# First layer's experts in units of three, three and two parts in place of four pairs

## The chip, the cores and the metric

One core of one Trainium2 chip runs the whole program. The metric is the device time of one launch in microseconds (us), as a median of several runs. A core has five engines that run independently and meet on semaphores: TensorE (PE, with its weight loads shown as PEld), VectorE (DVE), ScalarE (ACT), GpSimd (POOL) and SyncE (SP), which here only issues DMAs.

## The reference

The network has two layers on x of shape (4, 1024, 128), that is 4 batches of 1024 tokens. All four blocks are pre-norm with a residual:

```python
x = x + mamba(layernorm(x))        # selective scan: d_inner 256, 16 states, conv of 4 taps
x = x + moe_top2(layernorm(x))     # 8 experts, inner 336, gated by silu, two experts a token
x = x + linear_attention(layernorm(x))   # 16 heads of 8, decay scans of k and k*v, sigmoid gate
x = x + moe_top1(layernorm(x))     # 8 experts, inner 512, gelu, 256 rows kept per expert
```

The block that the change is about is the second line. Each token goes through its two best experts of eight, weighted by a softmax over the two:

```python
route = x @ router_w; w, sel = top_k(route, 2); w = softmax(w)
for e in range(8):
    h = x @ W1[e] + b1[e];  a, g = split(h)
    out += cw[:, e:e+1] * ((a * silu(g)) @ W2[e] + b2[e])
```

## The kernel before

The 4096 tokens are cut into 8 **parts** of 512 (`NB = 8`, `H = 512`), two to a batch (`PARTS = 2`), so that parts 0, 2, 4 and 6 begin a batch and carry no state in. Every engine runs through the same list of **steps** `t = 0 .. STEPS-1`, and in a step does whatever stages have their turn there; nothing but this list and the semaphores sets the order. `STEPS` is 257. A stage is written as a function of a part and of `k`, the number of steps since the stage began for that part.

- **The scan** (`inputs_of_scan` L547, `decays` L695, `scan` L1164, `output_of_scan` L1181, `outputs_of_scan` L562, `add_outputs` L907). Part `b` has steps `15 + 16 b` to `30 + 16 b`, one state of the 16 in each, so the scans take steps 15 to 142 without a gap. A step holds two 128x512 scans and one product on DVE, three products on POOL (L559 twice, L567 once), two exponentials on ACT (L707) and four accumulating matmuls on PE (L917). A part's inputs (convolution, dt) are made in the 15 steps before its scans.
- **The route** (`route` L1213), from 18 steps after a part's first scan: output product, residual, norm, router, top two. At its `k = 10` the second part of a batch also runs `slots_of_pairs` (L1268).
- **The first layer's experts**. The pairs (token, expert) of a batch are sorted by expert into tiles of 128 rows. An expert's rows begin on a tile border, so a batch needs up to `NTL = (2*1024 + 8*127) // 128 = 23` tiles, and that many always run: 4 x 23 = 92. In `experts` (L570) POOL scatters the normalised tokens `xn_f` with indirect DMAs into `token_scratch`, two a step in 8 steps. SP loads the tokens of 4 tiles at a time and for each tile its expert's weights (`load_weights` L422, 504 KB). PE runs one tile a step (`gate_up` L919, the lines L939 and L940); ACT takes the silu (`experts_silu` L788, line L795), DVE the product (`gated` L1298, line L1305, into `act_s`, a ring of `AR = 6`). Behind each group of 4 tiles PE makes the outputs (L1003, L1005), ACT copies them, SP stores them to `expert_scratch`. POOL gathers both rows of each token into `got` (L596, 8 DMAs a part), and DVE adds them to the residual (`combine` L1307, line L1316). `got` holds one part: the gather of a part waits for the `combine` of the part before.
- **Attention** (`attention` L1322 on DVE, L797 on ACT, L601 on POOL), 19 steps a part, and the **last layer's routing** (`moe` L1370, L826, `dispatch` L614), 11 steps, begun 22 steps after the attention.
- Behind the last step all engines run the **last layer's experts** from `dispatch_scratch`.

The turns before, in steps (batch: tiles; then its two gathers):

```
batch 0: scatter  60- 67, tiles  74- 96, gathers 102, 108    attention of parts 0, 1: 108, 124
batch 1: scatter  92- 99, tiles 106-128, gathers 134, 140    attention of parts 2, 3: 140, 156
batch 2: scatter 124-131, tiles 138-160, gathers 166, 172    attention of parts 4, 5: 172, 188
batch 3: scatter 156-163, tiles 170-192, gathers 198, 204    attention of parts 6, 7: 204, 215
```

The `combine` of a part is 5 steps behind its gather. ACT has to load another table whenever it goes between Exp/Ln and Silu/Tanh (`tables` L665, line L668). The side work of PE goes through two PSUM banks in the order of `side_fills` (L317).

Of the kernel before, what the change touches and what calls it, by code (L numbers as in the profile page):

```python
# [27 lines left out]
def build_program(nc, x, w_in, w_x, w_dt, w_out, cols, router, w1, b1, w2, b2, wqkv, wgate, wao,  # L28
# [23 lines left out]
    NTL = (2 * T + E * (TR - 1)) // TR  # L52
    GRP = 4
    NG = -(-NTL // GRP)
    MAXT = -(-T // TR)
    W1R, W2R, AR, BCR, UR = 4, 2 * GRP, GRP + 2, 6, 4
# [3 lines left out]
    SCAN0 = 15  # L60
    D_F, D_E, D_C, D_G = 18, 29, 93, 115
    TILE0 = 14
    TILE_AT = [TILE0 + p for p in range(NTL)]
    LOAD_AT = [TILE_AT[p - W1R] + 1 - (2 * N if p < W1R else 0) for p in range(NTL)]
    TOKENS_AT = [TILE_AT[GRP * g] for g in range(NG)]
    OUTS_AT = [TILE_AT[min(GRP * g + GRP, NTL) - 1] + 2 for g in range(NG)]
    GATHER_AT = [OUTS_AT[NG - 1] + 4, OUTS_AT[NG - 1] + 10]
    SOONER = 5
    LAST = 14

    def scan_at(b):
        return SCAN0 + N * b

    STEPS = scan_at(NB - 1) + D_G + LAST + 1

    xT_dram = nc.dram_tensor("bc_scratch", (NB, 2 * N, H), F32, kind="Internal").ap()
    xs_dram = [nc.dram_tensor(f"token_scratch{n}", (NTL * TR, D), F32, kind="Internal").ap() for n in range(2)]
    ys_dram = [nc.dram_tensor(f"expert_scratch{n}", (NTL * TR, D), F32, kind="Internal").ap() for n in range(2)]
# [3 lines left out]
    with ExitStack() as ctx:  # L82
# [44 lines left out]
        tile_no = sb("tile_no", [P, 3 * 8])  # L127
# [23 lines left out]
        xn_f = sb("xn_f", [P, PARTS, NT, D])  # L151
# [17 lines left out]
        x2n = sb("x2n", [P, NT, D])  # L169
# [22 lines left out]
        pair = sb("pair", [P, PARTS, 2, NT, E])  # L192
        pair_rank = sb("pair_rank", [P, PARTS, 2, NT, E])
# [3 lines left out]
        rk_f = sb("rk_f", [P, PARTS, NT, E])  # L197
        over = sb("over", [P, E, MAXT])
        ntile = sb("ntile", [P, 3, E])
        below = sb("below", [P, NTL, E])  # L200
        emap_f = sb("emap_f", [P, 2, NTL])
        emap = sb("emap", [P, 2, NTL], U32)
        sel = sb("sel", [BK, 2, NTL], BF16)
        slot_f = sb("slot_f", [P, PARTS, 2, NT])
        slot = sb("slot", [P, 2, PARTS, 2, NT], U32)
# [107 lines left out]
        def batches_at(t, begin):  # L313

            return [(i, t - scan_at(PARTS * i + PARTS - 1) - begin) for i in range(BATCH)]
# [1213 lines left out]
```

## Time and profile before

| | |
|---|---|
| device time, median of 3 runs | 1181.6 us (1179.06 to 1182.51) |
| the profiled execution's own time | 1178.96 us |
| its span, first to last instruction | 1177.2 us |
| PE busy | 861.5 us (73%) |
| DVE busy | 799.6 us (68%) |
| POOL busy | 710.9 us (60%) |
| ACT busy | 637.7 us (54%) |
| mean granted TensorE clock | 0.837 of 2.4 GHz |

The shares are means over stages that differ. To read them by stage one needs to know which step runs when. The scans do that up to step 142, since each step has exactly two (line L1178): the first scan of part 1 runs at 118.79 us, of part 2 at 193.06, part 3 at 276.93, part 4 at 372.99, part 5 at 475.00, part 6 at 576.31, part 7 at 696.20, and the last scan of part 7 at 811.28. Behind that, the silu of tile n (line L795) marks the step of that tile: tiles 52 to 69 (steps 143 to 160) run from 814.4 to 903.1 us, tiles 70 to 92 (steps 170 to 192) from 925.5 to 1009.1. The two `combine`s behind them (steps 203 and 209) run at 1031.15 and 1051.76, the attention of part 7 begins (step 215) at 1064.16, its last layer's routing (step 237) at 1105.65, and its `sidx`, the last result before the last layer's experts (step 245), is there at 1119.13.

### The profile page before, as it was taken

The page shows a single profiled execution, that of the slowest core. Times are in us where ns is not written, and L with a number is a line of the kernel's source. Part 1 is how long each engine was busy: PE and PEld are TensorE (multiplying, and loading weights), DVE is VectorE, ACT ScalarE, POOL GpSimd, SP SyncE. Part 2 cuts the span into 40 slices and gives each one's busy share as a digit, 9 for nine tenths or more (in the row PEclk, how much of TensorE's full clock was granted, in tenths as well). Part 3 has the DMA queues.
Part 4 walks back from the last instruction along what each step waited for, and adds up shares of the span by engine and source line. Part 5 has one row for each costly group of instructions (what it writes and reads, how often), then busy time and mean ns, then how long its engine had stood idle before and what let it go on. Part 6 is the DMA issues. An engine that isn't in the chain of part 4 may idle for free. (4 is left out here: it accounts for less than half of the span.)

```text
span 1177.2 us, 14533 instructions
## 1 busy us (share of the span) xinstructions
PE 861.5 (73%) x4024; PEld 563.0 (48%) x4024; DVE 799.6 (68%) x1741; ACT 637.7 (54%) x1007; POOL 710.9 (60%) x619
## 2 busy tenths in 40 slices
PE   4286786855788998778789977668868798725364
PEld 2032332421346766534557653345767788513254
DVE  5478979886867867677877787995635554656501
ACT  1467374572388889549668864244625364313331
POOL 3697878769866557987847587756106631443133
PEclk9698797986889999888889988678979799756577
DMA  9545434336434666745446555332666465100020
GB/s 283 113 123 127 125 105 123 98 98 178 115 112 119 202 185 192 214 119 149 118 137 177 150 172 184 94 94 81 203 203 200 135 173 168 54 24 12 20 69 27
DMA packets 135377, 155.26 MB, mean 132 GB/s; under 512 B 16070, under 2 KB 85823, under 8 KB 135169
## 3 DMA queue, kind: packets, MB, share of 16 engines
q1 hardware_dynamic: 128208, 138.83, 41.5%
q0 software_dynamic: 7088, 15.51, 4.1%
q8 instruction: 32, 0.52, 0.2%
q14 instruction: 49, 0.39, 0.1%
HBM read 134.35 MB, written 23.25 MB: 134 GB/s over the span
## 5 line engine op out<-in xcount | busy, mean ns | idle before, releaser
L559 POOL TENSOR_TENSOR ring<-chan,ring 128x512 f32<-128x512 f32 x256 | 322.8, 1279 | 167.8 <-DVE ps L1178 89.6
L917 PE MATMUL ps<-ring,consts_s 128*128 128x512 f32 x512 | 299.2, 716 | 83.1 <-POOL ring L567 82.9
L668 ACT ACT_TABLE_LOAD x175 | 224.5, 1283 | 57.4 <-PE ps L957 16.6
L707 ACT ACTIVATE ps<-chan,neg_a 128x512 f32<-128x512 f32 x256 | 175.7, 690 | 135.0 <-DVE ring L1186 66.4
L939 PE MATMUL ps<-xgT,w_s 128*112 128x128 f32 x1104 | 202.8, 310 | 49.1 <-DVE act_s L1305 25.4
L917 PEld LDWEIGHTS ps<-ring,consts_s 128*128 128x128 f32 x512 | 108.6, 228 | 214.3 <-POOL ring L567 110.7
L939 PEld LDWEIGHTS ps<-xgT,w_s 128*112 128x112 f32 x1104 | 168.1, 191 | 73.6 <-issue 31.5
L567 POOL TENSOR_TENSOR ring<-ring 128x512 f32<-128x512 f32 x128 | 164.7, 1287 | 0.4
L940 PE MATMUL ps<-sel,bias_s 72*112 72x128 bf16 x552 | 127.7, 231 | 0.0
L1178 DVE TENSOR_TENSOR_SCAN ring<-ps,carry,ring 128x512 f32<-128x512 f32 x64 | 81.9, 1280 | 65.1 <-ACT ps L707 35.9
L1178 DVE TENSOR_TENSOR_SCAN ring<-ps,ring 128x512 f32<-128x512 f32 x64 | 78.0, 1218 | 47.0 <-ACT ps L707 37.3
L1305 DVE TENSOR_TENSOR act_s<-ps,sg 112x384 f32<-112x384 f32 x92 | 50.8, 552 | 84.1 <-PE ps L940 43.5
L581 POOL DMA_INDIRECT token_scratch<-xn_f,slot x64 | 66.4, 1038 | 51.4 <-DVE slot L1286 35.7
L1186 DVE TENSOR_TENSOR ring<-ps,ring 128x512 f32<-128x512 f32 x128 | 88.5, 692 | 6.5 <-PE ps L917 2.2
L1178 DVE TENSOR_TENSOR_SCAN ps<-ps,ring 128x512 f32<-128x512 f32 x64 | 77.8, 1215 | 20.8 <-ACT ps L707 20.6
L1178 DVE TENSOR_TENSOR_SCAN ps<-ps,carry,ring 128x512 f32<-128x512 f32 x64 | 81.6, 1274 | 7.4 <-ACT ps L707 7.4
L596 POOL DMA_INDIRECT got<-expert_scratch,slot x64 | 67.9, 1061 | 27.1 <-issue 15.7
L940 PEld LDWEIGHTS ps<-sel,bias_s 72*112 72x112 bf16 x552 | 77.0, 139 | 0.0
L1003 PE MATMUL ps<-w_s,act_s 112*128 112x128 f32 x552 | 75.0, 285 | 0.8 <-ACT att L811 0.8
L957 PE MATMUL ps<-nT,w_tap 128*128 128x512 f32 x128 | 67.5, 677 | 10.9 <-ACT chan L753 10.2
L1003 PEld LDWEIGHTS ps<-w_s,act_s 112*128 112x128 f32 x552 | 71.1, 195 | 8.5 <-issue 5.2
L795 ACT ACTIVATE sg<-ps 112x384 f32<-112x384 f32 x92 | 45.1, 490 | 44.4 <-PE ps L940 41.9
(231 smaller groups left out, 1187.5 us busy)
## 6 DMA issues: line engine op xcount, KB each, us to landing
ring<-bc_scratch SPq DMA_DIRECT2D x128, 512.0 KB, 5.7
w_s<-in_w SPq DMA_DIRECT2D x92, 336.0 KB, 3.8
w_s<-in_w SPq DMA_DIRECT2D x92, 168.0 KB, 4.6
xg<-token_scratch SPq DMA_DIRECT2D x20, 256.0 KB, 5.6
expert_scratch<-yo SPq DMA_DIRECT2D x20, 256.0 KB, 5.8
dispatch_scratch<-ring POOLq DMA_DIRECT2D x1, 2064.0 KB, 10.7
chan<-dispatch_scratch SPq DMA_DIRECT2D x8, 258.0 KB, 2.8
res<-in_x SPq DMA_DIRECT2D x8, 256.0 KB, 13.3
```

The costliest lines, as they stand in the source:

```text
L559: G.tensor_tensor(bx[:, g % UR, :], dtu[:, b % 2, h, :], bc[:, m % BCR, 0, :], ALU.mult)\
L567: G.tensor_tensor(hc[:, m % CR, 0, :], hs[:, m % HR, :], bc[:, m % BCR, 1, :], ALU.mult)\
L596: G.indirect_dma_start(out=got[:, c, tt, :], out_offset=None, in_=ys_dram[i % 2], in_offset=bass.IndirectOffsetOnAxis(ap=slot[:, i % 2, pa ...
L668: S.preload_act_table_set(which)
L707: S.activation(dA[:, h, :], dt[:, b % 2, h, :], ACT.Exp, scale=neg_a[:, h, n:n + 1])\
L917: mm(yacc[:, h, :], ident, hc[:, (b * N + n) % CR, h, :], start=False, stop=(n == N - 1)).then_inc(acc_done, 1)
L939: mm(o_, w1_s[:, j % W1R, at:at + IC], tokens, start=True, stop=False)
L940: last = mm(o_, bias_s[:, at:at + IC], which, start=False, stop=True)
L957: last = mm(bank, w_tap[:, s, h * P:(h + 1) * P], nT[:, s:s + H], start=(s == 0), stop=(s == TAPS - 1))
L1003: mm(o_, act_s[:, j % AR, jj * TR:(jj + 1) * TR], w2_s[:, j % W2R, jj, :], start=(jj == 0), stop=False)
L1178: V.tensor_tensor_scan(to, dA[:, h, :], bx[:, g % UR, :], before, ALU.mult, ALU.add)\
L1186: V.tensor_tensor(hc[:, m % CR, 1, :], dA[:, 1, :], bc[:, m % BCR, 1, :], ALU.mult).then_inc(hc_dve, 1)
```

## The change

The sequence of parts is cut into three **units**, `UNITS = [(0,1,2), (3,4,5), (6,7)]`, whose pairs are sorted together, whatever the batch. A unit of three parts needs up to `(3072 + 8*127) // 128 = 31` tiles, one of two 23, so 85 tiles run in place of 92. Everything else follows from the later time at which a unit of three is routed: the steps are computed from the units.

```
unit 0 (parts 0 1 2): slots  75, scatter  76- 87, tiles  94-124, gathers 130 136 142
unit 1 (parts 3 4 5): slots 123, scatter 124-135, tiles 142-172, gathers 178 184 190
unit 2 (parts 6 7):   slots 155, scatter 156-163, tiles 173-195, gathers 201 207
attention of parts 0 to 7: 136 147 158 184 195 206 217 228   (STEPS 260)
last layer's routing, now 19 steps behind: 155 166 177 203 214 225 236 247
```

Besides, the ring `act_s` has 5 places in place of 6, `x2n` shares the memory of `num`, `tokT` has its own, `slot`, `emap` and `sel` have a place for each unit, and a scatter counts on a semaphore of its part: DVE waits for that of the part three before in place of the whole batch.

```diff
-    W1R, W2R, AR, BCR, UR = 4, 2 * GRP, GRP + 2, 6, 4
+    W1R, W2R, AR, BCR, UR = 4, 2 * GRP, GRP + 1, 6, 4
-    D_F, D_E, D_C, D_G = 18, 29, 93, 115
-    TILE_AT = [TILE0 + p for p in range(NTL)]
-    GATHER_AT = [OUTS_AT[NG - 1] + 4, OUTS_AT[NG - 1] + 10]
+    UNITS = [(0, 1, 2), (3, 4, 5), (6, 7)]
+    NTL = [(2 * H * len(unit) + E * (TR - 1)) // TR for unit in UNITS]
+    for unit, ntl in zip(UNITS, NTL):
+        ROUTED.append(scan_at(unit[-1]) + D_F + 11)
+        first_tile = ROUTED[-1] + NT * len(unit) + 6
+        if TILE_STEP:
+            first_tile = max(first_tile, TILE_STEP[-1] + 1)
+        OUTS_STEP += [first_tile + min(m + GRP, ntl) - 1 + 2 for m in range(0, ntl, GRP)]
+        TILE_STEP += [first_tile + m for m in range(ntl)]
+        for m, b in enumerate(unit):
+            GATHER_STEP[b] = OUTS_STEP[-1] + 4 + 6 * m
+            COMBINE_STEP[b] = GATHER_STEP[b] + 5
+    for b in range(NB):
+        ATT.append(max([COMBINE_STEP[b] + 1] + [at + 11 for at in ATT[-1:]]))
+    MOE = [at + 19 for at in ATT]
-        x2nT = tokT = sb("x2nT", [P, H])
+        x2nT = sb("x2nT", [P, H])
+        tokT = sb("tokT", [P, H])
+        x2n = num.rearrange("p (t d) -> p t d", d=D)
-        xs_scattered = [sem(f"xs_scattered{n}") for n in range(2)]
+        xs_scattered = [sem(f"xs_scattered{b}") for b in range(NB)]
...
# DVE, route, k == 4
-                    if i and first_part(b):
-                        dve.wait_ge(xs_scattered[(i - 1) % 2], ((i - 1) // 2 + 1) * PARTS * 2 * NT * 16)
+                    if b >= MOST_PARTS:
+                        dve.wait_ge(xs_scattered[b - MOST_PARTS], 2 * NT * 16)
...
# POOL
+            def scatter(u, k):
+                if not 0 <= k < len(UNITS[u]) * NT:
+                    return
+                b, tt = UNITS[u][k // NT], k % NT
+                if k == 0:
+                    pool.wait_ge(slot_ready, u + 1)
+                    pool.wait_ge(xn_ready["ffn"], UNITS[u][-1] + 1)
...
+                for c in range(2):
+                    G.indirect_dma_start(
+                        out=xs_dram[u % 2],
+                        out_offset=bass.IndirectOffsetOnAxis(ap=slot[:, u, PLACE[b], c, tt:tt + 1], axis=0),
+                        in_=xn_f[:, b % MOST_PARTS, tt, :], in_offset=None, bounds_check=MOST * TR - 1, oob_is_err=False)\
+                        .then_inc(xs_scattered[b], 16)
```

Three places in the order of the engines' instructions show what this moves. The line numbers of the changed kernel are other ones; the operations and names say what is the same.

ACT while part 6 is scanned, before: the exponentials of two steps (`chan,neg_a`), a tile's silu (`sg<-ps`) and the tanh of part 0's attention (`half_bg`), with the table loads between.

```order
L707 ACTIVATE ps<-chan,neg_a 128x512
L668 ACT_TABLE_LOAD
L795 ACTIVATE sg<-ps 112x384
L824 ACTIVATE att<-ps,half_bg 128x512
L668 ACT_TABLE_LOAD
L707 ACTIVATE ps<-chan,neg_a 128x512
L740 ACTIVATE chan<-chan 128x1024
L741 ACTIVATE chan<-chan 128x1024
L785 ACTIVATE yo<-ps 128x512
```

ACT at the same place after the change:

```order
L742 ACTIVATE ps<-chan,neg_a 128x512
L703 ACT_TABLE_LOAD
L828 ACTIVATE sg<-ps 112x384
L703 ACT_TABLE_LOAD
L742 ACTIVATE ps<-chan,neg_a 128x512
L775 ACTIVATE chan<-chan 128x1024
L776 ACTIVATE chan<-chan 128x1024
L818 ACTIVATE yo<-ps 128x512
```

The tile and its two table loads stand in both; the attention of part 0 is gone from here.

POOL while part 7 is scanned, before: a step of the scan is two products `ring<-chan,ring` and one `ring<-ring`, and in steps 124 to 131 the two scatters `token_scratch<-xn_f,slot` of a step stand between them.

```order
L559 TENSOR_TENSOR ring<-chan,ring 128x512 x2
L581 DMA token_scratch<-xn_f,slot 2944x128 x2
L567 TENSOR_TENSOR ring<-ring 128x512
L559 TENSOR_TENSOR ring<-chan,ring 128x512 x2
L581 DMA token_scratch<-xn_f,slot 2944x128 x2
L567 TENSOR_TENSOR ring<-ring 128x512
```

POOL in steps 130 and 131 after the change:

```order
L591 TENSOR_TENSOR ring<-chan,ring 128x512 x2
L614 DMA token_scratch<-xn_f,slot 3968x128 x2
L629 DMA got<-expert_scratch,slot 128x128 x2
L599 TENSOR_TENSOR ring<-ring 128x512
L591 TENSOR_TENSOR ring<-chan,ring 128x512 x2
L614 DMA token_scratch<-xn_f,slot 3968x128 x2
L629 DMA got<-expert_scratch,slot 128x128 x2
L599 TENSOR_TENSOR ring<-ring 128x512
```

In steps 130 to 133 the scatters of unit 1 and the gathers of part 0 now meet: four indirect DMAs in a step.

DVE behind the `combine` of part 7 (`res<-got,tokw,res`), before: the routing of part 5 begins, then comes the attention of part 6 (its first operation is `att<-att`).

```order
L1316 SCALAR_TENSOR_TENSOR res<-got,tokw,res 128x128 x8
L1135 BN_STATS st_moe<-res 128x6 x4
L1138 BN_AGGR mv_moe<-st_moe 128x2 x4
L1376 TENSOR_SCALAR var_moe<-mv_moe 128x4
L1377 TENSOR_SCALAR var_moe<-mv_moe 128x4
L1334 SCALAR_TENSOR_TENSOR att<-att 128x512
```

DVE behind the same `combine` after the change:

```order
L1345 SCALAR_TENSOR_TENSOR res<-got,tokw,res 128x128 x8
L1397 TENSOR_TENSOR res<-res,ps 128x512
L1363 SCALAR_TENSOR_TENSOR att<-att 128x512
L1366 SCALAR_TENSOR_TENSOR att<-att 128x512
L1369 SCALAR_TENSOR_TENSOR att<-decay,carry_kv,att 128x512
L1372 COPY carry_kv<-att 128x1
L1165 BN_STATS st_moe<-res 128x6 x4
```

Here the residual add ends the attention of part 4, the `att` operations are those of part 5, and the routing that begins is that of part 4. One part more of each is still to come behind this point than before.

## Rows read from the trace of the kernel before

**Rows 1.** Busy time by stretch: borders, length, then each engine, clock, DMA, GB/s.

```profile
core 0: us, PE busy (x) PEld busy (x) DVE busy (x) ACT busy (x) POOL busy (x), PEclk, DMA share, GB/s
118.50:193.00 74.50, 58.71 (x131) 24.44 (x130) 67.26 (x97) 41.22 (x57) 59.93 (x49) 0.82 0.40 114
193.00:276.60 83.60, 56.45 (x130) 23.52 (x128) 69.56 (x111) 47.29 (x90) 65.49 (x54) 0.84 0.43 117
276.60:372.70 96.10, 72.77 (x227) 37.27 (x228) 68.71 (x102) 56.29 (x72) 72.12 (x61) 0.80 0.49 138
372.70:474.70 102.00, 95.55 (x565) 68.53 (x564) 74.03 (x126) 87.61 (x139) 64.22 (x53) 0.98 0.60 181
474.70:576.00 101.30, 77.45 (x304) 44.78 (x304) 78.58 (x127) 66.43 (x86) 87.56 (x76) 0.88 0.54 153
576.00:696.00 120.00, 105.52 (x577) 73.75 (x577) 93.19 (x163) 92.21 (x147) 73.24 (x61) 0.93 0.55 160
696.00:813.50 117.50, 82.97 (x321) 51.56 (x322) 97.93 (x178) 49.12 (x74) 87.43 (x74) 0.77 0.39 116
813.50:903.00 89.50, 72.69 (x559) 66.63 (x557) 43.82 (x170) 38.29 (x61) 20.16 (x20) 0.89 0.58 173
903.00:925.00 22.00, 15.81 (x82) 12.86 (x81) 13.49 (x55) 9.78 (x19) 18.27 (x17) 0.70 0.51 155
925.00:1009.00 84.00, 75.50 (x613) 71.17 (x612) 40.43 (x145) 39.17 (x65) 22.20 (x21) 0.94 0.56 160
1009.00:1031.00 22.00, 13.45 (x66) 8.85 (x64) 16.08 (x63) 10.38 (x19) 11.96 (x11) 0.70 0.20 58
1031.00:1064.00 33.00, 10.49 (x30) 6.47 (x30) 19.03 (x61) 7.69 (x16) 15.00 (x14) 0.55 0.07 22
1064.00:1088.50 24.50, 13.66 (x45) 8.13 (x46) 15.42 (x62) 8.58 (x15) 8.09 (x8) 0.64 0.04 12
1088.50:1119.20 30.70, 9.55 (x41) 7.35 (x39) 18.66 (x109) 9.39 (x19) 5.17 (x5) 0.56 0.07 19
1119.20:1177.20 58.00, 32.94 (x208) 29.66 (x208) 5.44 (x24) 15.25 (x25) 19.63 (x20) 0.76 0.17 49
```

**Rows 2.** POOL in order of time while scatters run: start, us, operation.

```profile
300.33 1.31 POOL L567 TENSOR_TENSOR ring<-ring 128x512 f32<-128x512 f32 x1
...
304.25 1.02 POOL L581 DMA_INDIRECT token_scratch<-xn_f,slot  x1 [0.17 <-issue]
305.57 0.98 POOL L581 DMA_INDIRECT token_scratch<-xn_f,slot  x1 [0.30 <-issue]
306.56 1.30 POOL L567 TENSOR_TENSOR ring<-ring 128x512 f32<-128x512 f32 x1
```

**Rows 3.** ACT in order of time: a table load between two activations.

```profile
320.63 1.28 ACT L668 ACT_TABLE_LOAD   x1
321.92 0.69 ACT L753 ACTIVATE chan<-ps,cols_s 128x512 f32<-128x512 f32 x1
```

**Rows 4.** One of the page's costliest groups: ACT's table loads.

```profile
L668 ACT ACT_TABLE_LOAD x175 | 224.5, 1283 | 57.4 <-PE ps L957 16.6
```

**Rows 5.** Who waited for whom between 849 and 862 us.

```profile
PE ps L939 <- DMA w_s<-in_w: 11.1, 1, 11.1
```

**Rows 6.** DVE in order of time: the combines of parts 6 and 7.

```profile
1031.15 2.31 DVE L1316 SCALAR_TENSOR_TENSOR res<-got,tokw,res 128x128 f32<-128x128 f32 x8 [0.87 <-DMA got<-expert_scratch,slot]
1051.76 2.31 DVE L1316 SCALAR_TENSOR_TENSOR res<-got,tokw,res 128x128 f32<-128x128 f32 x8 [12.00 <-DMA got<-expert_scratch,slot]
```

**Rows 7.** PE in order of time: outputs of two tiles, then one tile's first matmuls.

```profile
884.24 0.88 PE L1003 MATMUL ps<-w_s,act_s 112*128 112x128 f32 x6
...
885.02 0.89 PE L1003 MATMUL ps<-w_s,act_s 112*128 112x128 f32 x6
...
887.37 0.42 PE L939 MATMUL ps<-xgT,w_s 128*112 128x128 f32 x2
...
889.28 0.50 PE L901 MATMUL ps<-consts_s,xg 128*128 128x128 f32 x3
```

More of the change, by code:

```diff
@@ L71, in scan_at @@
+    TILES = [range(sum(NTL[:u]), sum(NTL[:u + 1])) for u in range(NU)]
+    GROUPS = [[TILES[u][m:m + GRP] for m in range(0, NTL[u], GRP)] for u in range(NU)]
+    NG = [len(groups) for groups in GROUPS]
+    GROUP = [tiles for groups in GROUPS for tiles in groups]
+    UNIT_GROUPS = [range(sum(NG[:u]), sum(NG[:u + 1])) for u in range(NU)]
+    GROUP_OF = {j: g for g, tiles in enumerate(GROUP) for j in tiles}
+    MOST = max(NTL)
+    MAXT = MOST_PARTS * H // TR
+    SCAN0, D_F = 15, 18
     def scan_at(b):
@@ L76, in build_program @@
+    TOKENS_STEP = [TILE_STEP[tiles[0]] for tiles in GROUP]
+    LOAD_STEP = []
+    for u in range(NU):
+        for m, j in enumerate(TILES[u]):
+            at = TILE_STEP[j - W1R] + 1 if j >= W1R else 0
+            LOAD_STEP.append(max(at, ROUTED[u] + 1 + m) if m < W1R else at)
+    ATT = []
+    for b in range(NB):
+        ATT.append(max([COMBINE_STEP[b] + 1] + [at + 11 for at in ATT[-1:]]))
+    MOE = [at + 19 for at in ATT]
+    STEPS = MOE[-1] + 13
     xT_dram = nc.dram_tensor("bc_scratch", (NB, 2 * N, H), F32, kind="Internal").ap()
-    xs_dram = [nc.dram_tensor(f"token_scratch{n}", (NTL * TR, D), F32, kind="Internal").ap() for n in range(2)]
@@ L309, in parts_at, with units_at, attention_at, moe_at @@
         def parts_at(t, begin):
-            sooner = SOONER if begin >= D_C else 0
-            return [(b, t - scan_at(b) - begin + (sooner if b == NB - 1 else 0)) for b in range(NB)]
-        def batches_at(t, begin):
-            return [(i, t - scan_at(PARTS * i + PARTS - 1) - begin) for i in range(BATCH)]
+            return [(b, t - scan_at(b) - begin) for b in range(NB)]
+        def units_at(t):
+            return [(u, t - ROUTED[u]) for u in range(NU)]
+        def attention_at(t):
+            return [(b, t - ATT[b]) for b in range(NB)]
+        def moe_at(t):
+            return [(b, t - MOE[b]) for b in range(NB)]
         def side_fills(t):
@@ new lines, in experts @@
+            def experts(t):
+                for u in range(NU):
+                    for g in UNIT_GROUPS[u]:
+                        if t == TOKENS_STEP[g] - 4:
+                            load_tokens(u, g)
+                for j, at in enumerate(LOAD_STEP):
+                    if t == at:
+                        load_weights(j)
+                for u in range(NU):
+                    for g in UNIT_GROUPS[u]:
+                        if t == OUTS_STEP[g] + 2:
+                            store_outputs(u, g)
@@ new lines, in gather @@
+            def gather(b, tt):
+                if not 0 <= tt < NT:
+                    return
+                u = UNIT_OF[b]
+                if tt == 0:
+                    wait_last_two(pool, yo_stored, u)
+                    if b:
+                        pool.wait_ge(combined, 2 * b)
+                for c in range(2):
+                    G.indirect_dma_start(
+                        out=got[:, c, tt, :], out_offset=None, in_=ys_dram[u % 2],
+                        in_offset=bass.IndirectOffsetOnAxis(ap=slot[:, u, PLACE[b], c, tt:tt + 1], axis=0),
+                        bounds_check=MOST * TR - 1, oob_is_err=False).then_inc(gathered, 16)
@@ L629, in _ @@
                         inputs_of_scan(b, k)
-                for i, k in batches_at(t, D_E):
-                    experts(i, k)
-                for b, k in parts_at(t, D_C):
+                for u, k in units_at(t):
+                    scatter(u, k)
+                for b in range(NB):
+                    gather(b, t - GATHER_STEP[b])
+                for b, k in attention_at(t):
                     attention(b, k)
```

337 lines of the change are left out of this document (143 added, 194 removed).

## The prediction

> **What bounds the kernel now.** I read the busy times by stretch first, cut where the steps say who runs [rows 1], then POOL and ACT in order of time [rows 2, 3], then the waits of the stretches that looked odd [rows 5, 6]. The reader should see three kinds of stage. While the scans run (to 813.5 us), the 16 steps of a part take 74.5 us with neither tiles nor scatters (part 1), 102 with tiles in every step (part 4; PE busy for 95.6 and ACT for 87.6 of it), and 120 with tiles and an attention (part 6). In the tile stage behind the scans (813.5 to 1009) PE is the bound: 75.5 us busy of 84. In the last 110 us of steps (1009 to 1119) nothing is: PE 0.55 to 0.70 of its clock, DVE busy for about 60%, a chain of short operations from engine to engine. Behind that the last layer's experts take 58 us, which the change leaves alone.
>
> So the change has one question: 85 tiles in place of 92 is 7 tiles less work, but the units of three are routed later, so less of the rest lies beside the scans. Up to step 142 before there are 51 tiles, the attentions of parts 0 and 1 and a bit of part 2. After there are 32 tiles and seven steps of one attention. I price each stretch by a stretch of before that has the same content.
>
> **The scan, part by part** [rows 1].
>
> Parts 0 and 1 are unchanged.
>
> Part 2 loses its slots and three scatter steps (60 to 62) and becomes like part 1: 74.5 for 83.6, -9.
>
> Part 3 now has slots in step 75 and three scatter steps, at the very positions where part 2 had them before, and no tiles: 83.6 for 96.1, -12.5.
>
> Part 4 has scatters in steps 79 to 87. A scatter step is POOL-bound: from one L567 to the next 6.23 us, three products and two DMAs at 1.32 each [rows 2]. Nine such steps are 56 us. The six light steps behind them at part 1's 4.66 are 28, the one tile step about 6.4 (part 4's mean), and I add 3 because the route of part 3 and the inputs of part 5 now fall into scatter steps, where DVE and PE are late too. That makes 93 for 102.0, -9. If no such collision comes it is 90, if it comes in each of the nine steps at 1.5 us more it is 104.
>
> Part 5 has tiles in all 16 steps and nothing else: part 4 of before less its slots and three scatters, which part 2 against part 1 puts at no more than 9; I take 99, since beside tiles they are mostly hidden. For 101.3 that is -2.
>
> Part 6 has 14 tiles, slots and three scatter steps, and no attention: again part 4's 102 for 120.0, -18. This is the surest gain. It is the price of an attention beside tiles in the scan.
>
> Part 7 had 7 tiles, 16 steps of an attention and one routing; it keeps one tile and seven attention steps, but POOL has 18 scatter DMAs and all 16 gathers of parts 0 and 1. POOL's sum: 16 steps of three products at 1.27 = 61, 34 DMAs at 1.32 = 45, so 106, and with the steps in which it waits for a `combine` or a scan some 112 for 117.5, -5.5. Bounds: 106, and 120 if the four steps with four DMAs each (9.1 us a step) starve the scan and it doesn't recover.
>
> Sum of the scan stage: -56. Bounds -40 and -68. ACT loads fewer tables there too, since a tile beside exponentials costs two: the order has 32 table loads less in all, 32 x 1.28 = 41 us of ACT [rows 4]. That lies inside the terms above and is not counted again.
>
> **The tile stage behind the scan.** Before, 41 tiles run from step 143 to step 192 with a hole of nine steps between the batches: 89.5 + 22 + 84 = 195.5 us [rows 1]. After, the steps 143 to 195 each have a tile, 53 without a hole. Steps 143 to 160 have what they had (a tile each, route of part 7, one and a half attentions), so 89.5, including the 11.1 us wait of PE for weights, which stands right behind the big loads of the last layer's weights in SP's order and doesn't move [rows 5]. The other 35 steps at the 84 / 22 = 3.82 of steps 170 to 192 are 133.5; these steps hold as much attention per tile as there. Together 223 for 195.5, +27.5. Bounds: a tile's matmuls are 1.91 us and its outputs 0.78 at the full clock [rows 7], with some 0.6 a step for attention and routing 3.3, so +9; the 4.6 a step of steps 143 to 160 without the wait gives +55.
>
> **The steps without tiles.** Before, from the last tile to the last `sidx` is 110 us: 22 to the `combine` of part 6, 20.6 on to that of part 7 [rows 6], and the rest for what DVE still has to do: the attentions of parts 6 and 7 and the routing of 5, 6 and 7. After, attentions follow each other at 11 steps, one more of each kind stands behind the last `combine`, and the way to it is as long as before (outputs, store, 8 gathers, 8 gathers). One more period of 11 steps costs what the steps 215 to 226 cost, 24.5 us for a first part of an attention, a second part of another and half a routing. A full routing makes it 26 to 27. So +26 for one period. Bounds: +22, which is DVE's own work for one attention and one routing with no wait left (24.5 us had 15.4 busy), and +40, if a period is more like the 33 of steps 204 to 215 and the way to the last `combine` gets longer as well.
>
> **What costs nothing.** The semaphore of each part: the wait before (route of parts 2, 4 and 6 at their fifth step) was for scatters whose last stand two steps earlier in POOL's order; the new one is for scatters at least two steps back too. Gain 0, and at most the 2.5 us that a DMA takes to land, three times. `x2n` in the memory of `num` and `tokT` on its own: DVE writes `x2n` behind its own last read of `num`, 0. `act_s` with five places: `gated` of a tile waits one tile earlier for the outputs of the group before, so DVE now stands behind PE's outputs (four times 0.78 us) once in each group, while PE still has the gate half of the next tile to do. I put +2 for the 21 groups; bounds 0 and +12.
>
> **Sum.** -56 + 27.5 + 26 + 2 = -0.5 us on a span of 1177.2. The profiled execution took 1178.96 us, so 1178.5 by its own measure. It was 2.6 us below the median of the runs, so the forecast is about 1181 by the median; I round down to 1180. The forecast is no change. A difference below 0.3% (3.5 us) can't be told from none here.
>
> **Rivals.**
>
> 1. *The tail takes the work better than I think* (1165). More of each engine's work is at hand in each step, so waits that stand alone now overlap. What speaks for it: in the tail DVE idles for 40%, ACT for more [rows 1]; in a dense tile stage the clock is 0.94. Tile steps at 3.6 (-8), the extra period at 22 (-4) and part 4 without collision (-3) make 1165. Against it: every engine works strictly in the order of its steps, so independent work fills a wait only within a step or two.
>
> 2. *The attention becomes the pace of the tile stage* (1200). Attentions at 11 steps in place of 16 put their exponentials and DVE work beside every tile, and a tile's gate on PE waits for the silu behind two table loads. The place is steps 160 to 195; it decides the sign once those steps pass 3.95 us. At the 4.4 of the first stretch's kind, 35 x 0.55 = +20, so 1200. For it: steps 143 to 160 do run at 4.6 without the wait for weights. Against it: steps 170 to 192 held a whole attention and ran at 3.82.
>
> 3. *POOL jams in part 7* (1192): four indirect DMAs a step, 120 us for the part and the first `combine` late, and the tiles of unit 1 begin late. +12. Against it: DVE, not POOL, was fullest there (98 of 117.5), and that falls.
>
> 4. *Going between ACT's tables costs twice what its rows show* (1131), and is what a tile really costs beside the exponentials. 19 tiles leave the scan, each with two loads; at 1.28 more for each load 49 us more come back. Against it: the next activation starts 1.29 us after a load starts [rows 3], and part 4, with two loads for each of 16 tiles, has ACT busy for 87.6 of 102 us; 41 us more don't fit. The Trainium skill (ScalarE: Activation LUTs, "What ACT_TABLE_LOAD costs") gives about 2.66 us for each switch to another set, the load and a drain of 1.38; by that it would be 52 us more. The trace doesn't agree: it has the load and no drain behind it.
>
> Chances: forecast (1172 to 1190) 0.42, first rival 0.28, second 0.18, third 0.10, fourth 0.02. Range: the terms' bounds taken together, not all at their ends, give 1157 to 1203. Faster by over 0.3%: the first and fourth rivals and a quarter of the forecast's own range, 0.40. Same: 0.20. Slower: the rest of the forecast's range and the two slow rivals, 0.40.
>
> **What would show it.** Right: the first scans of parts 2, 3 and 4 as before (part 2), some 9 and 21 us sooner (parts 3 and 4); part 6's scan stretch near 102; the end of the scans near 757; the last tile near 980 to 985; from the last tile to the last `sidx` some 135 us; POOL fullest in part 7; 144 table loads in all. Wrong in its base if part 6 stays near 120 (attention was not its price), if the tile steps behind 160 run below 3.5 or above 4.3 us, or if the periods of the tail take more than 30 us.

## The result, and the profile after

The changed kernel takes 1191.5 us (median of 4 runs, 1187.0 to 1193.8), the kernel before in the same rounds 1180.3: ratio 1.0091, 95% interval 1.0053 to 1.0129. It is slower by 0.9%, some 11 us, where the forecast was no change. The profiled execution took 1187.0 us, the fastest of its runs, with a span of 1185.2; so the profiled executions differ by 8.0 us, and the other 3 are the spread of the runs.

Busy time by stretch of the changed kernel, cut like [rows 1]: the scans of parts 1 to 6 (columns: borders, length, each engine, clock, DMA), part 7 (to the tile of step 142; before, to that of step 143), the tile stage in two pieces, and the steps without tiles to the last combine, to the last attention, to the last `sidx`, and the end.

```profile
121.40:196.40 75.00, 58.28 (x132) 23.97 (x132) 67.33 (x97) 40.83 (x56) 60.01 (x48) 0.86 0.41 113
196.40:273.00 76.60, 57.52 (x132) 24.05 (x131) 66.16 (x97) 46.35 (x90) 60.51 (x50) 0.86 0.42 111
273.00:356.70 83.70, 58.70 (x129) 23.62 (x128) 70.55 (x111) 41.55 (x57) 65.16 (x54) 0.79 0.46 124
356.70:447.20 90.50, 65.83 (x162) 29.50 (x163) 64.39 (x97) 49.23 (x93) 81.50 (x69) 0.76 0.49 128
447.20:542.20 95.00, 89.89 (x509) 63.31 (x509) 71.08 (x114) 82.18 (x104) 59.39 (x49) 0.97 0.67 179
542.20:645.00 102.80, 94.08 (x528) 66.56 (x527) 73.67 (x124) 81.50 (x132) 63.49 (x53) 0.95 0.66 181
645.00:754.10 109.10, 59.46 (x128) 25.36 (x128) 74.06 (x121) 26.73 (x44) 95.11 (x84) 0.73 0.38 96
754.10:831.00 76.90, 60.63 (x418) 52.56 (x419) 38.55 (x120) 26.36 (x45) 16.77 (x15) 0.86 0.58 165
831.00:983.00 152.00, 139.54 (x1126) 131.14 (x1125) 72.79 (x263) 72.97 (x122) 58.06 (x56) 0.93 0.65 183
983.00:1027.10 44.10, 23.54 (x92) 14.96 (x91) 29.43 (x116) 18.44 (x33) 20.48 (x19) 0.69 0.15 41
1027.10:1071.20 44.10, 18.97 (x63) 12.53 (x62) 35.56 (x117) 13.94 (x29) 16.92 (x14) 0.62 0.04 12
1071.20:1128.40 57.20, 25.49 (x88) 17.41 (x88) 38.12 (x171) 18.72 (x36) 11.71 (x11) 0.56 0.06 16
1128.40:1185.20 56.80, 32.98 (x208) 29.65 (x208) 5.52 (x25) 15.26 (x25) 19.61 (x20) 0.77 0.17 50
```

The scans gained, part by part, and the tail gave it back. As differences against before, in us:

| stretch | forecast | measured |
|---|---|---|
| start, to the first scan of part 0 (50.1 before, 52.75 after) | 0 | +2.65 |
| scans, first of part 0 to the tile of step 143 (764.3 before, 704.1 after) | -56 | -60.2 |
| tiles, step 143 to 195 (194.8 before, to step 192; 226.1) | +27.5 | +31.4 |
| last tile to last combine (42.7; 44.1) | 0 | +1.4 |
| last combine to last `sidx` (67.4; 101.4) | +26 | +34.0 |
| the end (58.1; 56.8) | 0 | -1.3 |
| ring of five | +2 | (inside the others) |
| sum | -0.5 | +8.0 |

The stretch from the last `combine` to the last `sidx` is the largest miss. In it the kernel goes in periods of 11 steps: each has parts of two attentions and a routing, which ends with its `sidx`. The `sidx` of parts 3, 4, 5 and 6, of the changed kernel:

```profile
1026.99 0.17 DVE L1455 CAST sidx<-rank 128x4 uint32<-128x4 f32 x1
1056.38 0.17 DVE L1455 CAST sidx<-rank 128x4 uint32<-128x4 f32 x1
1085.94 0.17 DVE L1455 CAST sidx<-rank 128x4 uint32<-128x4 f32 x1
1112.82 0.17 DVE L1455 CAST sidx<-rank 128x4 uint32<-128x4 f32 x1
```

The periods take 29.4, 29.6 and 26.9 us. Much meets in one of them. POOL and then DVE in order of time, behind the `sidx` of part 4:

```profile
1057.33 1.02 POOL L654 DMA_INDIRECT dispatch_scratch<-rows,sidx  x1 [17.29 <-DVE sidx L1455]
...
1062.05 0.98 POOL L654 DMA_INDIRECT dispatch_scratch<-rows,sidx  x1 [0.30 <-issue]
1063.04 1.29 POOL L638 TENSOR_TENSOR att<-att 128x512 f32<-128x512 f32 x1
1064.26 1.29 POOL L642 TENSOR_TENSOR att<-att 128x512 f32<-128x512 f32 x1
```

```profile
1059.74 1.22 DVE L1369 TENSOR_TENSOR_SCAN att<-decay,att 128x512 f32<-128x512 f32 x1
...
1062.50 3.09 DVE L1405 TENSOR_SCALAR var_moe<-mv_moe 128x4 f32<-128x4 f32 x1
1065.50 0.16 DVE L1406 TENSOR_SCALAR var_moe<-mv_moe 128x4 f32<-128x4 f32 x1
...
1068.49 1.14 DVE L1151 SCALAR_TENSOR_TENSOR rt_moe<-r_moe 128x8 f32<-128x8 f32 x1
```

POOL has the four dispatch DMAs of part 4 (L654) just ahead of the products of part 6's attention (L638, L642). The input of the first of them, from DVE (L1369), is there at 1060.96; it begins at 1063.04. And a DVE instruction on 4 numbers a partition takes 3.09 us, its neighbour on as many 0.16: it begins during POOL's last dispatch DMA and ends at 1065.59, as POOL's two products end (1065.55). The Trainium skill (SBUF — State Buffer, "SBUF: two separate sides") says that DVE, in some of its modes and with two inputs in SBUF, and GpSimd take one pair of ports as an exclusive lock, and the loser is blocked for the whole instruction. The trace agrees in that the DVE instruction is held, by 2.9 us here and by 1.0 at L1151; here it is held past the end of one POOL instruction, until the third of them is done. That this lock is what holds it here, no run tried.

### The profile page after: what moved, and what is told of

It reads as the page before. It is cut to its first block and busy times, and to the rows that moved or that the text cites. A ratio compares the mean times of both kernels' runs of the same rounds, so it can differ in the third digit from the quotient of the medians.

```text
span 1185.2 us, 14005 instructions
## 1 busy us (share of the span) xinstructions
PE 853.9 (72%) x3842; PEld 543.1 (46%) x3842; DVE 786.2 (66%) x1721; ACT 593.2 (50%) x964; POOL 709.7 (60%) x623
## 5 line engine op out<-in xcount | busy, mean ns | idle before, releaser
L948 PE MATMUL ps<-ring,consts_s 128*128 128x512 f32 x512 | 311.5, 743 | 131.8 <-POOL ring L599 131.8
L971 PE MATMUL ps<-xgT,w_s 128*112 128x128 f32 x1020 | 186.3, 309 | 38.2 <-ACT sg L828 16.6
L703 ACT ACT_TABLE_LOAD x143 | 183.5, 1283 | 51.5 <-PE ps L989 14.7
L971 PEld LDWEIGHTS ps<-xgT,w_s 128*112 128x112 f32 x1020 | 153.8, 191 | 59.7 <-issue 33.3
L1335 DVE TENSOR_TENSOR act_s<-ps,sg 112x384 f32<-112x384 f32 x85 | 47.0, 553 | 136.6 <-PE ps L1036 85.3
L972 PE MATMUL ps<-sel,bias_s 72*112 72x128 bf16 x510 | 117.5, 230 | 0.0
L629 POOL DMA_INDIRECT got<-expert_scratch,slot x64 | 66.5, 1039 | 58.4 <-DVE res L1345 26.9
L654 POOL DMA_INDIRECT dispatch_scratch<-rows,sidx x32 | 33.2, 1038 | 110.1 <-DVE sidx L1455 102.5
L1033 PE MATMUL ps<-w_s,act_s 112*128 112x128 f32 x510 | 70.8, 289 | 1.0 <-DVE act_s L1335 0.9
L972 PEld LDWEIGHTS ps<-sel,bias_s 72*112 72x112 bf16 x510 | 70.8, 139 | 0.0
L1033 PEld LDWEIGHTS ps<-w_s,act_s 112*128 112x128 f32 x510 | 66.8, 198 | 5.7 <-issue 3.4
L828 ACT ACTIVATE sg<-ps 112x384 f32<-112x384 f32 x85 | 41.6, 490 | 52.8 <-PE ps L972 52.3
```

What stands on the lines that cost most here:

```text
L629: G.indirect_dma_start(out=got[:, c, tt, :], out_offset=None, in_=ys_dram[u % 2], in_offset=bass.IndirectOffsetOnAxis(ap=slot[:, u, PLACE[ ...
L703: S.preload_act_table_set(which)
L948: mm(yacc[:, h, :], ident, hc[:, (b * N + n) % CR, h, :], start=False, stop=(n == N - 1)).then_inc(acc_done, 1)
L971: mm(o_, w1_s[:, j % W1R, at:at + IC], tokens, start=True, stop=False)
L972: last = mm(o_, bias_s[:, at:at + IC], which, start=False, stop=True)
L1033: mm(o_, act_s[:, j % AR, jj * TR:(jj + 1) * TR], w2_s[:, j % W2R, jj, :], start=(jj == 0), stop=False)
```

## The experiments

The theories on where the loss comes from:

- A: the later attentions themselves cost it.
- B: the ring of five costs it (B' in e8: ring, semaphores and memory cost next to nothing, the turns are all).
- C: the routing 19 steps behind its attention, in place of 22.
- D: attentions eleven steps apart in place of sixteen.
- F: the dispatch stands ahead of the next attention's products on POOL. G: that doesn't matter.
- H: SP issues the last layer's weights ahead of those of the tiles.
- K: what counts is how late the last parts come, and the account by stages predicts another grouping too.

Each ratio is to the kernel before in the same rounds, with its 95% interval.

**e1, the ring of five in the kernel before.** Edit: `AR = GRP + 1`.

> The kernel before with one edit: act_s has 5 places in place of 6. The changed kernel's trace has DVE waiting 85 us in all for PE's outputs (line L1036) ahead of the product into act_s. Theory A (the units' later steps make the loss: 31 us in the tile stage and 34 us behind the last combine, against 60 won in the scan): those waits replace waits for the tile itself, and the ring alone costs 0 to 4 us. Theory B (the ring makes the loss): 23 groups of 4 tiles at 0.5 us or more each, so 10 to 15 us slower than before.

Measured: 1180.5, ratio 1.0007 (0.9978 to 1.0036). It costs nothing there.

**e2, the ring of six in the changed kernel.** To make room `x2nT` and `tokT` share memory again, as before the change, with the wait that this needs.

```diff
-    W1R, W2R, AR, BCR, UR = 4, 2 * GRP, GRP + 1, 6, 4
+    W1R, W2R, AR, BCR, UR = 4, 2 * GRP, GRP + 2, 6, 4
-        x2nT = sb("x2nT", [P, H])
-        tokT = sb("tokT", [P, H])
+        x2nT = tokT = sb("x2nT", [P, H])
...
# ACT, attention, k == 4
+                    if b >= 2:
+                        filled(act, "logits", b - 2)
```

> The changed kernel with the ring act_s at 6 places again; to make room the tokens of the last layer's routing share the memory of the attention's tokens, with the wait for the routing two parts back, as the kernel before has it. Theory A: 0 to 4 us faster than the changed kernel, so still 0.6 to 0.9% slower than the kernel before. Theory B: 10 us or more faster than the changed kernel, so level with the kernel before.

Measured: 1185.5, ratio 1.0044 (1.0021 to 1.0068) beside 1.0091. It looks like 5 us, but the intervals meet, and its tile stage is as long as the changed kernel's (225.8 against 226.1). Left open, and taken up in e13.

**e3, the changed kernel with pairs**: `UNITS = [(0, 1), (2, 3), (4, 5), (6, 7)]`, 92 tiles.

> The changed kernel with the units (0,1), (2,3), (4,5), (6,7), so 92 tiles again; the rule for the steps stays the changed one: attentions at 108, 119, 140, 151, 172, 183, 204, 215, routing 19 steps behind, 247 steps, ring of 5. Theory A (the units are the cause): the last combine to the last sidx goes back from 101 us to 67 or less, the scan stage back to 760 us or so, and the time is at or below the kernel before, 1170 to 1180. Theory B (ring) or C (what else the new rules do, routing at 19 steps beside POOL's products): it stays 8 us or more slower than before.

Measured: 1198.5, ratio 1.0169 (1.0137 to 1.0202). Neither theory had foreseen that: pairs under the new rules are slower than pairs under the old and than units of three. Something in the rules costs more than the units.

**e4, the kernel before with scratches of 31 tiles**, that is with as many bytes zeroed by POOL's queue at the start as after the change.

> The kernel before with both token scratches at 31 tiles in place of 23, so that 1 MB more is set to zero at the start, as in the changed kernel. There the first scan starts 2.65 us later, because the bias load that POOL waits for lands at 42.8 us in place of 39.8. If the zeroing is the cause: first scan at 52.7 us and 2.5 to 3 us slower as a whole. If the later start has another cause (layout of memory, the longer program): no change.

Measured: 1182.6, ratio 1.0021 (0.9999 to 1.0043). That is 0 to 5 us, with none at the edge of the interval. The first scan runs at 54.25 us (50.1 before). It shows in every profile: in the ten kernels with scratches of 31 tiles the first scan runs at 51.7 to 55.2 us, in the seven with 23 tiles at 48.6 to 51.2. This is the +2.65 that the sum left out. POOL in order of time, of the kernel before and then of this one: the same cast waits for the same load, which comes 6 us later.

```profile
39.82 0.84 POOL L539 CAST bias_s<-att 8x800 bf16<-8x800 f32 x1 [28.33 <-DMA att<-in_b]
```

```profile
45.96 0.84 POOL L539 CAST bias_s<-att 8x800 bf16<-8x800 f32 x1 [34.03 <-DMA att<-in_b]
```

That the zeroing and this load share the DMA engines is the likely reason; no view shows it for this load.

**e5, the routing 22 steps behind.** Edit: `MOE = [at + 22 for at in ATT]`.

> The changed kernel with the last layer's routing 22 steps behind its attention, as before, in place of 19. Three more steps at the end, and the routing no longer stands in the steps of the next attention in which POOL has its products. Theory A (what is lost is the later attentions themselves): the tail's periods stay at 28 to 29 us, three steps are added, about 1192 to 1196. Theory C (the offset of 19 puts the routing's small DVE operations beside POOL's products): the periods fall to 26, three steps at 2 us come back, the time falls to 1186 or less.

Measured: 1207.6, ratio 1.0234 (1.0203 to 1.0265). C is refuted: against 22 the offset of 19 is a gain, of 17 us for three steps. (For pairs too 22 is no faster: e8 against e7.) The periods from `sidx` to `sidx` are 32.2 and 33.0 us, where the changed kernel has 29.4 and 29.6. At 22, which is two periods of 11, a routing begins in the very step in which an attention begins; that this is the reason was not tried by another offset.

**e6, unit 0's attentions sixteen steps apart.**

```diff
-        ATT.append(max([COMBINE_STEP[b] + 1] + [at + 11 for at in ATT[-1:]]))
+        ATT.append(max([COMBINE_STEP[b] + 1] + [at + (16 if b in (1, 2) else 11) for at in ATT[-1:]]))
```

> The changed kernel with the attentions of unit 0 sixteen steps apart (136, 152, 168) in place of eleven (136, 147, 158); all else, the tail too, as it was. Theory D (attentions at eleven steps beside tiles crowd ACT and DVE: they set the pace of the steps in which two of them overlap): the tile stage of 226 us loses 5 to 10, about 1183 to 1187. Theory A (the tile stage is paced by what is in it, wherever it stands): same amount of work in the same steps up to 195, so within 2 us of 1191; it may lose up to 4 where the last of the three now overlaps the first of unit 1.

Measured: 1189.6, ratio 1.0093 (1.0061 to 1.0124). D is refuted for the units: in the profile the tile stage is 3.3 us shorter (222.8), and the way to the last `combine` 4.0 us longer (48.1).

**e7, pairs, odd parts' attentions sixteen steps behind the even ones'** (`16 if b % 2 and b < 7 else 11`).

> The changed kernel with UNITS as four pairs and the attentions of parts 1, 3 and 5 sixteen steps behind those of 0, 2 and 4 as before the change (108, 124, 140, 156, 172, 188, 204, 215), the routing 19 steps behind. The pairs with eleven steps took 1198.5. Theory D (the spacing of eleven is what makes the pairs slow): 1180 to 1186, with a tile stage near 195 us (211 at eleven). Theory C (the routing at 19): stays at 1192 to 1198.

Measured: 1178.6, ratio 0.9984 (0.9954 to 1.0013), against 1.0169 for e3. D holds for the pairs, with 22 us by the ratios (20 by the times), though the tile stage takes 201.0 us against 211.0 and not the 195 expected. The profiles show the place, by the silus of the tiles. In e3 part 3's attention begins in step 151 and not 156, and steps 143 to 160 take 98.0 us against 90.0 in e7. Part 1's begins in 119 and not 124, and the scans of part 6 take 122.9 against 118.0. Steps 160 to 170, which have no tile, take 21.6 and 20.2, though e7 has more of an attention in them. So the spacing of eleven takes work out of steps that must be waited through anyway and puts it beside tiles. That this is the reason is argued from the steps, not shown by a run of its own, and it doesn't hold everywhere: part 5's attention begins in 183 and not 188, and steps 172 to 192 take 85.6 and 86.4.

**e8, as e7 with the routing at 22**: all turns of before, the rest of the change kept, but for the scratches. They go by the largest unit (`MOST`), so with pairs they have 23 tiles as before, and the expectation is wrong to count their zeroing.

> As the one before, and the routing 22 steps behind its attention: all the turns of the kernel before, with the changed kernel's ring of five, semaphore of each part, shared memory and larger scratches. Theory B' (those four cost next to nothing, the turns are all): 1181 to 1185, that is the 1180.3 of before and some 2 us of zeroing and start. If it stays above 1190, the cause is in the memory or the semaphores, and neither the units nor the turns explain the loss.

Measured: 1182.0, ratio 1.0028 (1.0005 to 1.0051). Semaphores, ring and shared memory cost 3 us between them (0.6 to 6). So the 0.9% is in the units, their turns and their larger scratch: the changed kernel's 1.0091 against e7's 0.9984.

**e9, POOL's dispatch behind the attention's products.**

```diff
             def dispatch(b, k):
-                if k == 10:
+                if k == (15 if b < NB - 2 else 10):
```

> The changed kernel with POOL's four indirect DMAs of the last layer's dispatch five steps later (k = 15 in place of 10, parts 0 to 5), so that they stand behind the next attention's three products and not in front of them. In the trace of the changed kernel the dispatch runs from 1057.33 to 1063.03 us in the period 1041.7 to 1071.2, and the products of the next attention begin only at 1063.04. Theory F (in the tail the dispatch holds up the attention's products, and that is much of why a period is 29 us and not 26.5): the periods fall to 25 or 26, three of them, so 8 to 12 us less, 1179 to 1184. Theory G (the products come that late for their inputs, or DVE waits for the shared port wherever they run): periods stay at 28 to 29, within 3 us of 1191.

Measured: 1187.2, ratio 1.0049 (1.0028 to 1.0069): 4 to 5 us, half of what F expected. The intervals of the two kernels meet, so this run alone doesn't settle it; e11 against e10 does, with the same edit (7 us), and so do the profiles below. POOL and then DVE of this kernel, at the same place:

```profile
1068.71 1.26 POOL L638 TENSOR_TENSOR att<-att 128x512 f32<-128x512 f32 x1 [15.91 <-DVE att L1369]
...
1075.40 1.02 POOL L654 DMA_INDIRECT dispatch_scratch<-rows,sidx  x1 [0.15 <-issue]
```

```profile
1070.10 1.12 DVE L1405 TENSOR_SCALAR var_moe<-mv_moe 128x4 f32<-128x4 f32 x1
...
1074.13 1.14 DVE L1151 SCALAR_TENSOR_TENSOR rt_moe<-r_moe 128x8 f32<-128x8 f32 x1
```

The product now waits for DVE and for nothing else, and the small instruction is held for 1.12 us in place of 3.09; the one at L1151 is held as before. The `sidx` of parts 3, 4, 5 and 6:

```profile
1035.41 0.17 DVE L1455 CAST sidx<-rank 128x4 uint32<-128x4 f32 x1
1063.99 0.17 DVE L1455 CAST sidx<-rank 128x4 uint32<-128x4 f32 x1
1091.60 0.17 DVE L1455 CAST sidx<-rank 128x4 uint32<-128x4 f32 x1
1117.35 0.17 DVE L1455 CAST sidx<-rank 128x4 uint32<-128x4 f32 x1
```

The periods fall from 29.4, 29.6 and 26.9 us to 28.6, 27.6 and 25.8. From the last `combine` to the last `sidx` it is 97.5 us in all three kernels with this edit (e9, e11, e13), and 101.2 to 101.9 in four with the same turns without it (the changed kernel, e2, e6, e10).

**e10, the last layer's weights issued later.** In the changed kernel SP issues nine loads in step 147. SP's DMA issues there in order of time, then ACT's silus of the tiles of steps 150 and 151:

```profile
780.22 12.57 SPq L514 DMA_DIRECT2D ring<-in_wo  x8
793.97 0.37 SPq L463 DMA_DIRECT2D w_s<-in_w  x1
```

```profile
784.44 0.49 ACT L828 ACTIVATE sg<-ps 112x384 f32<-112x384 f32 x1 [1.42 <-PE ps L972]
801.36 0.49 ACT L828 ACTIVATE sg<-ps 112x384 f32<-112x384 f32 x1 [11.19 <-PE ps L972]
```

No tile's weights are issued for 12.6 us, and 17 us lie between the two tiles. PE's wait, the issue it waited for, and the share of the DMA engines in these 20 us (the last number but one):

```profile
799.23 0.55 PE L971 MATMUL ps<-xgT,w_s 128*112 128x128 f32 x1 [7.78 <-DMA w_s<-in_w]
```

```profile
794.52 0.35 SPq L465 DMA_DIRECT2D w_s<-in_w  x1
```

```profile
782.00:802.00 20.00, 9.76 (x56) 7.75 (x54) 5.16 (x17) 2.81 (x6) 0.00 (x0) 0.74 1.03 301
```

These weights took 4.7 us from issue to use, which is also the median of their group on the profile's page; what was late is their issue. That is what [rows 5] showed as a wait for a DMA: it was for its issue. But the nine loads are 4 MB, and the DMA engines were full all the while (1.03). So SP's order and the bytes ahead are two causes for the late issue, and the edit moves both; it doesn't tell them apart. The gap costs something behind it as well: from 797 to 805 us the granted clock is 0.50, and two of the gate's matmuls take 0.71 us where they took 0.42 before the gap.

```diff
-            def last_layer_weights():
-                sp.wait_ge(acc_done, NB * N * NH)
-                sp.dma_start(wi_s, wi.rearrange("e h i -> h e i")).then_inc(wd_loaded[0], 16)
-                for e in range(ED):
-                    sp.dma_start(wo_s[:, e, :, :], ...
+            def last_layer_weights(e):
+                if e == 0:
+                    sp.wait_ge(acc_done, NB * N * NH)
+                    sp.dma_start(wi_s, wi.rearrange("e h i -> h e i")).then_inc(wd_loaded[0], 16)
+                sp.dma_start(wo_s[:, e, :, :], ...
-                if t == scan_at(NB - 1) + N + 4:
-                    last_layer_weights()
+                if 0 <= t - scan_at(NB - 1) - N - 54 < ED:
+                    last_layer_weights(t - scan_at(NB - 1) - N - 54)
```

> The changed kernel with the last layer's weights (nine loads on SP's queue) issued one a step from step 197 on, behind the last tile's loads, in place of all in step 147. In the traces SP issues those of wo for 12 us, and there the silu of the tile of step 151 comes 15 to 17 us behind that of step 150. Theory H (SP's issue is the wait: the tiles' weights stand behind it): the gap closes to 5, the tile stage falls by 10 to 12, the time to 1180 to 1182. Rival (the tile stage is paced by PE and the gap only moves the wait): less than 4 us.

Measured: 1182.5, ratio 1.0021 (1.0004 to 1.0038). H holds in its size: 8 us by the ratios. In the profiled runs the tile stage is 211.4 us for 226.1; of these 14.7 us some 3.6 are given back on the way to the last `combine` (46.6 for 44.1) and at the end (57.8 for 56.8), and the scans, whose code is the same, took 3.8 longer, which is their spread. The silus of the same two tiles:

```profile
786.64 0.49 ACT L828 ACTIVATE sg<-ps 112x384 f32<-112x384 f32 x1 [1.42 <-PE ps L972]
794.80 0.49 ACT L828 ACTIVATE sg<-ps 112x384 f32<-112x384 f32 x1 [1.42 <-PE ps L972]
```

**e11, both edits.**

> The two edits of the runs before this one together. They stand in different stages, the tile stage and the tail, so if both hold the gains add: 1170 to 1174. If F falls, as the one with the weights alone.

Measured: 1175.1, ratio 0.9960 (0.9934 to 0.9986). The two gains add (15 us by the ratios, where e9 and e10 have 5 and 8): faster than the kernel before.

**e12, e7 with the weights later.**

> The pairs at the turns of before with the routing at 19 (1178.5, as before the change), and the last layer's weights one a step from step 197 on. Theory H: the same 12 us of SP's issuing stand in its tile stage, so the same 10 to 12 us go, 1167 to 1170. Rival: the hole of nine steps between the tiles of batches 2 and 3 takes up what is won, and it stays within 4 us of 1178.

Measured: 1170.0, ratio 0.9906 (0.9872 to 0.9940), that is 9 us from e7's 0.9984. The rival, that the hole between the tiles takes up the gain, falls.

**e13, e11 with a ring of six** (the edit of e2).

> The kernel with both edits (dispatch later, weights later: 1175.1, ratio 0.996) and act_s with six places as before the change (tokT and x2nT share their memory again). Theory B (the ring of five costs 5 us once the tiles run without a hole): 1169 to 1172, ratio 0.991 to 0.993. Rival (the 5.5 us between the changed kernel and its ring of six were spread of the runs): ratio 0.994 to 0.998.

Measured: 1172.7, ratio 0.9957 (0.9930 to 0.9985), by the ratio the same as e11. The page's groups of DVE's product, of e11 and then of e13 (busy, mean ns, idle time before them, what ended most of it):

```profile
L1335 DVE TENSOR_TENSOR act_s<-ps,sg 112x384 f32<-112x384 f32 x85 | 47.1, 554 | 123.8 <-PE ps L1036 71.5
```

```profile
L1336 DVE TENSOR_TENSOR act_s<-ps,sg 112x384 f32<-112x384 f32 x85 | 47.0, 553 | 84.9 <-ACT sg L827 49.4
```

The ring of five does make DVE wait for the outputs, and 39 us of idle time go with it, but the time hardly moves. With e2's 5 us beside this 0, B is worth some 0 to 5 us in the changed kernel, and how much of that stays open.

**e14, UNITS = (0,1), (2,3,4), (5,6,7).** `expert_scratch` has one scratch a unit; 270 steps.

> UNITS = (0,1), (2,3,4), (5,6,7): 85 tiles as in the changed kernel, but a unit of three comes last: 45 tiles and three gathers stand behind the scans' end, with a hole of 17 steps, and 270 steps in place of 260. Theory K (what counts is how late the last parts are routed and combined, priced by stage): scans to about 793 us, last tile near 1013 (14 tiles at 4.6, a hole of 38, 31 tiles at 3.8), 60 us on to the last combine, 80 to the last sidx, 57 for the end: 1210, give or take 10. Rival (the number of tiles decides, their place hardly): within 5 us of 1191.

Measured: 1264.5, ratio 1.0695 (1.0668 to 1.0722). The same 85 tiles: the number of tiles doesn't decide. But my account missed it by 54 us. Its scans, its 14 tiles, the hole, its last 31 tiles, to the last combine, to the last `sidx`, the end:

```profile
51.70:808.60 756.90, 562.30 (x2039) 309.24 (x2040) 580.99 (x931) 461.11 (x720) 546.75 (x448) 0.84 0.48 129
811.00:880.10 69.10, 51.11 (x419) 47.36 (x418) 22.95 (x103) 19.83 (x33) 5.06 (x6) 0.90 0.59 170
880.10:931.90 51.80, 10.88 (x60) 7.93 (x58) 5.72 (x24) 7.38 (x13) 38.92 (x39) 0.57 0.38 110
931.90:1060.00 128.10, 107.93 (x860) 100.23 (x860) 62.26 (x193) 56.99 (x95) 25.22 (x21) 0.95 0.52 142
1060.00:1120.70 60.70, 19.16 (x79) 13.48 (x77) 26.13 (x120) 13.32 (x24) 35.66 (x35) 0.61 0.17 46
1120.70:1206.20 85.50, 35.49 (x116) 23.44 (x116) 56.72 (x224) 27.65 (x51) 17.43 (x15) 0.58 0.04 11
```

The scans end 15 us later than I had put it; the tiles take 5 and 10 us more; the hole takes 52 for 38; and the last stretch takes 86 for 80. Those are 50 of the 54. The hole holds nearly all of the last unit's 24 scatters (22.7 us of POOL's 38.9 busy), whose tokens the tiles wait for; that this sets its length was not tried.

**e15, the kernel before with the weights later**, the edit of e10 alone.

> The kernel before, with nothing changed but the last layer's weights issued one a step from step 197 on. Theory H: 10 us less, 1168 to 1172. Rival (in the pairs at routing 19 the gain came together with the routing's place): within 5 us of 1180.

Measured: 1169.5, ratio 0.9903 (0.9881 to 0.9926), 11 us. With e12 the fastest of all, and the simplest. It helps both kernels, and the kernel before no less (8 and 11 us), so this wait is no part of the loss: with the weights later in both, the units are 14 us slower by the ratios (1.0021 against 0.9903), where they were 11.

## Why the prediction was wrong

**The form was right.** Scans sooner, tiles and tail later, nearly cancelling. The scan stage was forecast at -56 and gave -60.2: part 3 12.4 for 12.5, part 4 11.5 for 9, part 6 17.0 for 18. Part 5 gave 6.4 for 2, part 2 7.3 for 9, and part 7 6.3 for 5.5. POOL is the fullest engine of part 7, as forecast. The table loads are 143; the forecast says 144, but its own 32 fewer than 175 are 143.

**The step that failed is the tail's extra period**: "So +26 for one period". The last `combine` to the last `sidx` grew by 34. I priced the period by [rows 1]'s 24.5 us of steps 215 to 226, where the attention of part 7 runs with half a routing, and made it 26 to 27 for a whole one. The periods of the changed kernel hold a whole routing and a dispatch ahead of the next attention's products, and take 29.4 and 29.6. The extra period so explains some 3 of the 8 us above forecast; the rest lies in the attentions and routings that stood behind the last `combine` before as well, which the sum put at nothing. e9 shows that 4 of the 8 are the order of POOL's dispatch and products, over three periods; that DVE instructions are held while POOL works is seen in the rows, and its price by itself wasn't tried. My upper bound of +40 held it. The way to the last `combine`, which I said could grow, grew by 1.4. By the trace the whole forecast missed by 8.5 us: 8 of the tail, 3.9 of the tile stage, 2.65 of the start and 1.4 of the way to the last `combine`, less 4.2 of the scans, 1.3 of the end and the 2 for the ring. That it is no more is in part luck.

**The start was left out** (+2.65): a larger scratch is a larger zeroing, and the diff's `MOST * TR` said so. e4 puts it at 0 to 5 us of the whole, and the first scans at some 3 us.

**The tile stage** was 223 forecast, 226.1 measured: steps 143 to 160 90.8 for 89.5, the rest 135.4 for 133.5, and 0.7 less in the base. Small, but wrong in a sentence: I took the wait at [rows 5] as part of every version. It hung on nine loads issued ahead of the tiles' weights, free to be moved, and was worth about as much as the whole loss (8 us in e10 and 11 in e15, against 11).

**The ring** was put at +2 with bounds 0 and +12. The runs leave 0 to 5.

**The rivals.** The second (attention as the pace of the tile stage, 1200) didn't happen where I put it: steps 160 to 195 ran at 3.87 us, under its border of 3.95, and e6 moved the attentions there for nothing. The third (POOL jams in part 7) didn't: the part took 111.8 us to the tile of step 143 (118.2 before), where I had put 112 and the rival 120. That its 1192 is the measured time is chance. The first lost on the price of the period and on that of the tile steps (3.6); only its part 4 without collision came true, at 90.5. The fourth is excluded by the scan stage of -60. I hadn't thought of the one that decides between pairs and units: under the same rules, with turns that suit each, pairs are 1.1% faster (e7 0.9984, the units 1.0091; with weights later 0.9906 against 1.0021). At these turns seven tiles less don't pay for attentions that come later.

What stays open: the ring's share; 4 us of the tail's 8 above forecast, which may be the holding of DVE, the half routing more, or both; and whether the tiles' weights were late by SP's order or by the 4 MB ahead of them.

## What to carry to other kernels

Price a period of a tail by everything that meets in it, other queues' DMAs too, and not by the nearest period that holds less. Steps that must be waited through may be a free place: ask of each shift whether it moves work out of them (e3, e7), or makes two stages begin in one step (e5). Both are argued here, not shown. And when an engine waits for a DMA, look first at when the DMA was issued, and what was issued ahead of it: here one move of nine loads gave 0.7 to 1%, in kernels in which 7 tiles fewer gave nothing.

## What was not expected of the hardware

Eight loads of `wo[e]` (256 KB in 512 pieces of 512 bytes each) occupied SP's queue for 12.57 us, 1.6 each in the mean, while the load of a tile's `w1` (336 KB in longer pieces) took 0.37 us in the row behind them. In e10, where no tile's loads stand beside them, six of them took 6.96 us. The single issues differ widely, from 0.58 to 4.95 us in the changed kernel, though the loads are alike. So bytes alone don't give the cost of issuing; the number of pieces and the full DMA engines (1.03) are both candidates, and neither was tried.

A DVE instruction that needs 0.17 us can be held for 1 to 3 us while POOL works: 3.09 us beside the end of a dispatch DMA and two products, 1.12 in e9 beside one product, 1.14 at L1151 beside another.
